# The odd chunks of the token weights on ScalarE's DMA queue

### What does this kernel compute?

```python
def _L0_tok_ref(x, weight, bias, mask):
    B, E, G, P = (8, 16, 5000, 128)
...
    W = weight * mask[None, :, :]
    out = jnp.einsum('bg,egp->bep', x, W)
    return out + bias[None, :, :]
...
h = _L0_tok_ref(x, L0_tok_weight, L0_tok_bias, L0_tok_mask)
h = h + _L0_attn_ref(_layernorm(h, axis=-1))
h = h + _L0_ffn_ref(_layernorm(h, axis=-1), ...)
```

### Which lines change?

ScalarE issues the odd chunks (1, 3 and 5 ahead of its gate loads, 7 to 35 in a loop behind the rounding of the gate weights); SP issues the even ones, the rest, and, as before, all of the tail (chunks 36 to 38). Tiles, slots, semaphores and the compute are the same.

```diff
         @block.sync
         def _(eng):
-            for r in range(RING):
+            for r in range(0, RING, 2):
                 eng.dma_start(ring[:, r, :], tiles[r]).then_inc(tile_loaded[r], 16)
                 if r == 0:
 
                     eng.dma_start(rest_tile[:, :], rest).then_inc(rest_loaded, 16)
             with eng.Fori(1, LOOPS) as i:
-                for r in range(RING):
+                for r in range(0, RING, 2):
 
                     eng.wait_ge(chunk_used, RING * i + (r + 1 - RING))
...
         @block.scalar
         def _(eng):
+            for r in range(1, RING, 2):
+                eng.dma_start(ring[:, r, :], tiles[r]).then_inc(tile_loaded[r], 16)
             eng.dma_start(gate_w_sb[:, :], gate_w).then_inc(gate_loaded, 16)
             eng.dma_start(gate_b_sb[:, :], gate_b).then_inc(gate_loaded, 16)
...
             eng.wait_ge(gate_loaded, 32)
             eng.activation(gate_hi[:, :], gate_w_sb[:, :], ACT.Copy).then_inc(gate_rounded, 1)
+            with eng.Fori(1, LOOPS) as i:
+                for r in range(1, RING, 2):
+                    eng.wait_ge(chunk_used, RING * i + (r + 1 - RING))
+                    eng.dma_start(ring[:, r, :], tiles[bass.ds(RING * i + r, 1)].rearrange("a p c -> (a p) c"))\
+                       .then_inc(tile_loaded[r], 16)
             eng.wait_ge(h_summed, 2)
```

### What did one profiled run look like?

How to read it: one execution, slowest core, us unless ns; L and a number is a source line. 1 busy time by engine, 2 the same in 40 slices (tenths; PEclk the granted TensorE clock), 3 DMA queues, 4 the chain that set the end, 5 groups by cost and what they waited for, 6 DMA issues and landing times.

```text
span 254.2 us, 3059 instructions
## 1 busy us (share of the span) xinstructions
PE 213.5 (84%) x970; PEld 128.4 (51%) x970; DVE 219.4 (86%) x231; ACT 106.0 (42%) x159; POOL 87.5 (34%) x78
## 2 busy tenths in 40 slices
PE   0499876776776776888879999899999999999993
PEld 0123211211211211227866787688888888888882
DVE  0899888888888888876987899999999999999974
ACT  2000000000000000016759995988877888876650
POOL 5000000000000000030340755287979779797521
PEclk9999999999999999999999999999999999999999
DMA  7999999999999999972022200342332222222002
GB/s 225 395 424 424 419 423 423 427 420 422 423 427 420 422 422 427 404 272 85 1 88 80 80 4 0 101 155 83 113 121 98 83 83 83 91 75 85 1 0 83
DMA packets 10350, 55.99 MB, mean 220 GB/s; under 512 B 1235, under 2 KB 2259, under 8 KB 5597
## 3 DMA queue, kind: packets, MB, share of 16 engines
q1 hardware_dynamic: 10182, 55.89, 55.6%
q10 hardware_dynamic: 160, 0.00, 0.0%
HBM read 55.32 MB, written 0.57 MB: 220 GB/s over the span
## 4 chain that ended last, share of the span: by engine, by line
PE 50%; DMA 25%; DVE 15%; ACT 7%; issue 2%; SPq 0%; DVEq 0%
DMA ring<-tiles_dram 23%; PE psum L723 12%; PE psum L852 6%; PE psum L853 6%; PE psum L854 6%; DVE ring L219 6%; PE psum L829 6%; PE psum L825 6%; PE psum L824 5%; ACT ring L452 2%; DMA rest_tile<-rest_dram 2%; DVE before L637 1%; DVE act_lo L659 1%; PE psum L763 1%; ACT w_hi L417 1%
## 5 line engine op out<-in xcount | busy, mean ns | idle before, releaser
L219 DVE TENSOR_TENSOR ring<-ring 128x2048 f32<-128x2048 f32 (+2 forms) x44 | 89.7, 2058 | 13.1 <-DMA ring<-tiles_dram 13.0
L723 PE MATMUL psum<-ring 128*64 128x512 f32 x312 | 77.7, 623 | 22.6 <-DVE ring L219 22.5
L659 DVE TENSOR_TENSOR act_lo<-ring,act_hi 128x1024 fp32r<-128x1024 f32 x40 | 70.5, 1797 | 1.0 <-ACT act_hi L457 0.3
L723 PEld LDWEIGHTS psum<-ring 128*64 128x64 f32 x312 | 20.3, 140 | 80.7 <-DVE ring L219 53.3
L452 ACT ACTIVATE ring<-psum,bias_now 128x512 f32<-128x512 f32 x80 | 53.2, 685 | 10.8 <-PE psum L829 8.2
L360 ACT ACTIVATE h_rows<-psum 128x512 f32<-128x512 f32 x1 | 0.6, 598 | 105.9 <-PE psum L723 105.9
L343 POOL TENSOR_TENSOR acc<-acc,part 128x512 f32<-128x512 f32 x19 | 34.0, 1787 | 28.5 <-DVE part L669 28.5
L219 POOL TENSOR_TENSOR ring<-ring 128x512 f32<-128x512 f32 x1 | 1.7, 1715 | 103.3 <-DMA ring<-tiles_dram 103.3
L315 POOL TENSOR_TENSOR w_lo<-w_raw,w_hi 128x512 fp32r<-128x512 f32 x20 | 33.2, 1660 | 0.0
L824 PE MATMUL psum<-t_hi,w_hi 128*128 128x512 f32 x80 | 31.6, 395 | 0.3 <-ACT t_hi L427 0.3
L825 PE MATMUL psum<-t_hi,w_lo 128*128 128x512 f32 x80 | 31.5, 394 | 0.0
(11 more groups left out here) (115 smaller groups left out, 175.0 us busy)
## 6 DMA issues: line engine op xcount, KB each, us to landing
ring<-tiles_dram SPq DMA_DIRECT2D x37, 1120.0 KB, 11.8
w_raw<-experts_dram SPq DMA_DIRECT2D x10, 514.5 KB, 3.5
ring<-cw_dram SPq DMA_DIRECT2D x10, 512.0 KB, 3.7
ring<-tiles_dram SPq DMA_DIRECT2D x3, 256.0 KB, 10.7
ring<-tiles_dram SPq DMA_DIRECT2D x1, 608.0 KB, 10.7
ring<-tiles_dram SPq DMA_DIRECT2D x1, 512.0 KB, 11.6
ring<-tiles_dram SPq DMA_DIRECT2D x1, 352.0 KB, 10.2
out_dram<-y SPq DMA_DIRECT2D x1, 256.0 KB, 2.4
```

Of the source, the lines that this page charges most:

```text
L219: return eng.tensor_tensor(w, w, m, ALU.mult)
L659: eng.tensor_tensor(act_lo[:, j % 2, cols], act[:, j % 2, cols], act_hi[:, j % 2, cols].bitcast(F32), ALU.subtract).then_inc(act_split, 1)
L723: return eng.matmul(banks[n // 2][el * B:(el + 1) * B, :], tile[0:parts, P:W0], tile[0:parts, c:c + 512], start=start, stop=stop)
```

### How long did it take before?

| what | value |
| --- | --- |
| median of 3 runs | 255.72 us (255.69 to 255.76) |
| the profiled execution's span | 254.2 us |
| VectorE busy | 219.4 us (86%) |
| TensorE busy | 213.5 us (84%) |
| ScalarE busy | 106.0 us (42%) |
| chain of waits, transfers of the chunks | 23% of the span |
| load of a chunk, from issue to landing (median) | 11.8 us |
| first 128 x 512 activation of ScalarE on the token sums (L360) | starts at 113.59 us |

### Did it help?

The kernel now needs 1.5% more time.

The changed kernel takes 259.75 us (median of 4 runs, 258.94 to 260.26) against 255.74 us for the kernel before (255.69 to 256.23). The ratio is 1.0151, with an interval of 1.0131 to 1.0172: 4.0 us slower. The profiled execution took 259.52 us and has a span of 257.6 us, against a span of 254.2 us before.

A forecast was written before the change was run, and what follows sets the result against it. It took the kernel up to 105 us to be bound by the volume of the chunk transfers at 423 GB/s. Its terms, 1.0 - 0.3 + 0.8 = +1.5 us, gave 257.2 us, range 255.2 to 259.2.

The forecast's parts named there:

- The stage is bound by the volume of the transfers: Up to 105 us: DMA engines at share 1.01 and 423 GB/s, so a second queue leaves the middle's rate unchanged.
- the rest lands near 10 us: Start: chunk 1 shares the engines with chunk 0, so the rest lands one transfer later than its 7.33 us.
- a delay of 2.7 us in the first refill: Start: masking, matmuls and first refill up to 2.7 us later; 1.6 us hidden, about 1 us lost (+1.0).
- The slow stretch of the transfers from 6 to 9 us: Start: the gap at 335 GB/s may be filled, giving back up to 0.6 us; counted as -0.3 us.
- VectorE reaches the tail up to 1.9 us late: End: if chunks 34 and 35 land as a pair, chunk 35 is masked after 34; counted as +0.8 us.
- the case between: End: between chunks 34 and 35 landing as a pair (1.9 us) and queues out of step (near zero); 0.8 us taken.
- the case that I had put at 1.9 us: End: chunks 34 and 35 land as a pair, and VectorE reaches the tail 1.9 us late.
- The way in which the change would have made the kernel faster: Middle: one queue holds the rate; 30 waits of 0.38 us go, end near 244 us; over 0.2% faster had chance 0.13.
- all three of the sum's terms: Late start +1.0 us, filled gap of 6 to 9 us -0.3 us, VectorE late at the tail +0.8 us.
- the term at the start: Start: the late rest delays masking, matmuls and first refill, with about 1 us lost; +1.0 us in the sum.

### Why was the prediction right on the direction and wrong on the size?

I forecast 257.2 us, 1.5 us more than before; it took 259.75 us, 4.0 us more.

The main cause: with two queues the DMA engines work on two chunks at once instead of one after the other. The rest (the short piece behind chunk 0, the first that is masked and multiplied) lands at 10.25 instead of 7.33 us, and with it the first mask, the first matmul and the first refill (the load into a slot that a used chunk has left) come 2.9 us later. By then the loads of the first pass (the rest and chunks 0 to 5, one for each of the six slots) are through, so the DMA engines run dry at 20 us for want of a free slot; that is 0.80 MB or 1.9 us of transfer. At the end chunk 35 lands only 0.7 us ahead of chunk 36, the first of the tail (chunks 36 to 38), and VectorE has both on its hands at once. The runs show both halves. The split of the first pass alone took 258.63 us against 255.76 (+2.9 us), the split of the loop alone 256.60 (+0.8 us); together 3.7 us, and the full change cost 4.0. The two do not simply add: each holds some 0.3 us outside the span, and with the loop alone split the tail came 0.7 us late where the full change has a lag of 1.5 us. And with one queue throughout, but the rest loaded one chunk later, the kernel took 258.01 us (+2.25 us): the hole needs no second queue, only a late rest.

- The stage is bound by the volume of the transfers, and a second queue brings no bytes: right. The rate between 50 and 76 us is 423 GB/s with one queue and with two. By the Trainium skill, page "Trainium Kernel Development and Optimization", section "Key Constraints", DMAs issued from SP's and ScalarE's queues run on the same 16 DMA engines and interleave, and issuing from several engines saves only the sequencer's issue time; the trace agrees on the rate, 423 GB/s either way, and shows a cost beside it, the 4.0 us of this change.
- Chunk 0 shares the engines with chunk 1, so the rest lands near 10 us: right. Chunks 0 and 1 landed at 6.7 and 9.9 us before and at 9.4 and 9.7 us after, and the rest at 10.25 us. The Trainium skill, page "DMA: Bandwidth & Descriptors", section "Queues, rings and completion order", has each DMA engine take turns between the queues that have work, packet by packet; the two landings 0.3 us apart agree with it. The shares are not always even: with the rest moved ahead of chunk 0, the chunks 1 and 0 were issued 0.5 us apart and landed at 7.3 and 12.1 us.
- Of a delay of 2.7 us in the first refill, 1.6 us would be hidden by slack and 1 us lost: this term was mis-sized. The delay was 2.9 us (17.17 to 20.08 us) and less was hidden. I took 4.7 us for a lone chunk from issue to landing, 2 us of it without a row of the kernel before; it is 5.0 us (issued 20.1, landed 25.1 us), so chunk 6, which landed at 23.5 us before, had 1.3 us of slack and came 1.6 us late. But the landing of one chunk was the wrong measure: what the rest of the stage inherits is the time in which the engines moved nothing. By 22 us they had moved 0.78 MB less, by 24 us 0.80 MB, 1.9 us of transfer. The second refill, issued at 22.75 us, added next to nothing to that; it landed 5.0 us after its issue, 1.6 us late. By the tail the landings of the full change were 2.2 us late (the step from 1.9 to 2.2 us was not resolved). It was 2.1 us with the split first pass alone, and 2.4 us with the rest one chunk later on one queue, where the engines lost another 0.4 us between 24 and 50 us (416 against 422 GB/s).
- The slow stretch of the transfers from 6 to 9 us would be filled and give back 0.3 us: it gave nothing. It went from 335 to 382 GB/s, and the next stretch from 424 to 370; up to 12 us the two kernels moved 3.65 and 3.67 MB.
- At the end VectorE reaches the tail up to 1.9 us late if chunks 34 and 35 land as a pair, near zero if the queues fall out of step, and I took 0.8 us for the case between: mis-sized, and the pair was another. Chunks 35 and 36 landed 0.7 us apart, and VectorE came to chunk 36 1.5 us after it landed. With the last pass alone put back on one queue it waited for chunk 36 again, and the time fell to 258.52 us. Which chunks come together decides the size. With the loop alone split VectorE took 34 and 35 together, the case that I had put at 1.9 us, and it reached the tail only 0.7 us later than before: chunk 34 landed at 101.05 us, 2.2 us ahead of chunk 35, and not together with it.
- Not foreseen: 0.4 us outside the span. Every kernel here that issues chunks on ScalarE's queue runs 1.8 to 2.0 us longer than its span; those that don't, the kernel before and the one with the late rest, 1.5 us. The cause is open.
- The way in which the change would have made the kernel faster, that one queue and not the DMA engines holds the rate, didn't occur: with two queues VectorE still waits for transfers at 423 GB/s.

In sum I forecast 1.0 - 0.3 + 0.8 = 1.5 us; the stage lost 2.2 + 1.5 = 3.7 us, and 0.4 us came outside the span. Behind the stage the profiled run was 0.3 us faster than the kernel before (140.3 against 140.6 us), which leaves 3.8 us, its 259.52 us against 255.74. The way of the time was right, and so was what moves (the late rest, the late first refill, the lag at the tail); all three of the sum's terms were off the same way. With the rest alone moved ahead of chunk 0 in the changed kernel, the time fell to 257.32 us against 255.69, and its chunk 36 landed 0.3 us late instead of 2.2: the term at the start is the late first refill.

### What carries over to other kernels?

Where the DMA engines are full, as here, a second queue brings no rate but changes the order of arrival: two transfers share the engines, and the first lands late. Look at what waits for the first landing, follow it to the first refill, and count how long the engines move nothing until that refill runs; that time, and not only the landing of one chunk, is what the rest of the stage inherits. At the end of such a pipeline ask which arrivals come together, and whether the consumer has time to work them off before its last piece.

### What did the runs show of the hardware?

- A transfer of 1120 KB issued into an empty queue at the hole landed 5.0 to 5.1 us after its issue in four kernels (20.1 to 25.1 us in the full change), although at 423 GB/s it is 2.7 us of transfer. In the full pipeline the same transfer takes 11.8 us.
- A small head start of one queue can matter much: with the rest ahead of it, chunk 0 was issued 0.5 us behind chunk 1 on the other queue and landed at 12.1 us, chunk 1 at 7.3 us; with both issued at 0.8 us they landed at 9.4 and 9.7 us. Whether the half microsecond or the rest in front does it was not tried.
- Runs of most changed kernels spread more: 258.94 to 260.26 us for the full change, 257.70 to 258.82 us with the late rest, 257.27 to 258.55 us with the rest first, but 255.50 to 255.97 us for the kernel before in the same sets of runs as the experiments (up to 256.23 us beside the full change) and 256.41 to 257.10 us with the loop alone split, where no hole is. In the profiles the second refill follows the first by 1.7 us (first pass split alone) to 2.9 us (last pass on one queue); where the spread comes from was not settled.
- The 0.4 us outside the span come with chunk loads on ScalarE's queue, in five kernels of five. What they are spent on no view of the profile shows, and it was not tried.
